# Two-layer decoder: expert rows spread over all units, one routing tile, three gate/up banks, packed last half units, new order

## What was changed

The hidden rows of the experts are dealt out anew: each of the first 22 units holds eight rows of every expert, so one tile of routing weights (`crs`, its second half for the shared expert) serves all units. It is made by four float32 matmuls per batch, written to bank K[3] and evicted once. The `expand` matrix, its load, its matmuls and the bfloat16 split are gone. The logits go to K[3], gate and up rotate over three banks, a unit's down product follows three units later, and the hidden ring has four places, the weight ring six. The last unit of both feed-forward blocks, which is at most half full, has gate and up columns packed in one 128-column weight, and works on 64 rows. The gate/up of the first three units stands ahead of the routing phase `br3` in the order of the back, the filler matmuls before `br3` in the last batch are dropped, and all four order tables are new.

```diff
-MW_RING = 5
+MW_RING = 6
+HID_RING = 4
+HALF = P // 2
...
-BACK = ["bq1", "bq2", "bq3"] + BMAX[:9] + ["bn0"] + BMAX[9:] + BG[:1] + ["bn1"] + BG[1:] + ["ba1", "ba2", "br1", "br2", "br3"] + BE + ["bout"]
...
-AFTER_PE = {"load": 2, "qkv": 1, "at1": 1, "at2": 2, "at3": 1, "at4": 2, "at5": 1, "at6": 1, "at7": 7, "oa": 2, "ob":
-            4, "xa": 1, "xb": 1, "xc": 3, "xd": 5, "fa1": 2, "fa3": 1, "fg0": 1, "fg1": 1, "fg2": 2, "fg4": 1, "fg5":
-            1, "fd1": 1, "fd2": 1, "fd3": 2, "m1": 1, "m2": 2, "m5": 1, "d1": 1, "d2": 2, "d3": 1, "d4": 1, "s3": 2,
-            "s4": 1, "s5": 3, "s6": 1, "s7": 2, "s8": 1, "s9": 2, "s10": 1, "s11": 1, "s12": 1}
...
+BACK = ["bq1", "bq2", "bq3"] + BMAX[:9] + ["bn0"] + BMAX[9:] + BG[:1] + ["bn1"] + BG[1:] + ["ba1", "ba2", "br1", "br2"] + BE[:3] + ["br3"] + BE[3:] + ["bout"]
...
+AFTER_PE = {"load": 2, "qkv": 1, "at1": 1, "at3": 2, "at4": 2, "at5": 2, "at6": 1, "at7": 7, "oa": 2, "ob": 5, "xa":
+            1, "xb": 1, "xc": 3, "xd": 3, "fa1": 1, "fa2": 1, "fa3": 1, "fg0": 1, "fg1": 1, "fg2": 1, "fg4": 1, "fg5":
+            1, "fd1": 1, "fd2": 2, "fd3": 2, "m1": 2, "m2": 2, "m4": 2, "d2": 1, "d3": 1, "d4": 1, "s0": 1, "s1": 1,
+            "s3": 2, "s5": 1, "s6": 3, "s7": 1, "s8": 1, "s9": 2, "s10": 2, "s11": 1, "s12": 1}
...
-IDLE_LAST = {"bq3": 11, "bn0": 4, "br1": 9, "br3": 10}
+IDLE_LAST = {"bq3": 11, "bn0": 4, "br1": 9}
...
-        expand = sb("expand", [P, MT1 * P], BF16)
...
-        cb = sb("cb", [P, TT, 32])
-        cbr = sb("cbr", [P, TT, 32])
-        cp = sb("cp", [P, TT, 96], BF16)
-        c_t = sb("c_t", [P, S], BF16)
-        crs = ao[:, 0:4, :].rearrange("p (r m) n -> p r m n", r=2)
-        thg, hraw = ao[:, 4:6, :], ao[:, 6:8, :]
-        spare = sb("spare", [P, (KT + 3) * S])
+        cb = sb("cb", [P, TT, E1 + 1])
+        cbx = sb("cbx", [P, TT, P])
+        crs = ao[:, 0:2, :]
+        thg, hraw = ao[:, 2:5, :], ao[:, 5:8, :]
+        spare = sb("spare", [P, (KT + HID_RING) * S])
         x5t = spare[:, 0:KT * S].rearrange("p (k t) -> p k t", k=KT)
-        hid1 = spare[:, KT * S:(KT + 3) * S].rearrange("p (r t) -> p r t", r=3)
+        hid1 = spare[:, KT * S:].rearrange("p (r t) -> p r t", r=HID_RING)
...
-            sp.dma_start(expand[:, :].bitcast(mybir.dt.int32), ins["expand"]).then_inc(weights_in, 16)
...
                     m = BE.index(ph)
-                    pool.wait_ge(*ab.at(f"cr{m // 2}", b))
+                    if m == 0:
+                        pool.wait_ge(*ab.at("crs", b))
                     pool.wait_ge(*db.at(f"gu{m}", b))
-                    if m >= 3:
-                        pool.wait_ge(*pb.at(f"down{m - 3}", b))
-                    g.tensor_tensor(hid1[:, m % 3, :], hraw[:, m % 2, :], crs[:, (m // 2) % 2, m % 2, :], ALU.mult)\
+                    if m >= HID_RING:
+                        pool.wait_ge(*pb.at(f"down{m - HID_RING}", b))
+                    r = P if m < MT1 - 1 else HALF
+                    g.tensor_tensor(hid1[0:r, m % HID_RING, :], hraw[0:r, m % 3, :], crs[0:r, int(m >= MTE), :],
+                                    ALU.mult)\
                         .then_inc(gb.step(f"hid{m}"), 1)
...
                 if ph == "br3":
-                    act.wait_ge(*pb.at("c_t", b))
-                    copy(c_t[0:96, :], halfword(K[2])[0:96, 0:S], ab, "c_t")
+                    act.wait_ge(*pb.at("route", b))
+                    copy(crs.rearrange("p m n -> p (m n)"), K[3][:, :], ab, "crs", scale=0.5)
                 if ph in BE:
                     m = BE.index(ph)
-                    p = m // 2
                     act.wait_ge(*pb.at(f"gu{m}", b))
-                    if m >= 2:
-                        act.wait_ge(*db.at(f"gu{m - 2}", b))
-                    a.activation(thg[:, m % 2, :], K[m % 2][:, 0:S], ACT.Tanh, scale=0.5)\
+                    if m >= 3:
+                        act.wait_ge(*db.at(f"gu{m - 3}", b))
+                    r = P if m < MT1 - 1 else HALF
+                    a.activation(thg[0:r, m % 3, :], K[m % 3][0:r, 0:S], ACT.Tanh, scale=0.5)\
                         .then_inc(ab.step(f"th{m}"), 1)
-                    if m % 2 == 0:
-                        act.wait_ge(*pb.at(f"cr{p}", b))
-                        if p >= 2:
-                            act.wait_ge(*gb.at(f"hid{2 * p - 3}", b))
-                        copy(crs[:, p % 2, :, :], two(K[2]), ab, f"cr{p}")
...
-                for u, w in enumerate((wgate, wup)):
+                for u, w in enumerate((wgate, wup) if m < MT0 - 1 else (wgate,)):
                     for k in range(KT):
                         mm(F[3 * (m % 2)][:, u * S:u * S + S], w[:, k, m * P:m * P + P], xt[:, k, :],
                            k == 0 and u == 0, False)
 
             def down0(m):
                 for t in range(TT):
-                    last = mm(F[1 + t][:, 0:FDN], hid0[:, m, t * P:t * P + P], wdown[:, m, :],
+                    r = P if m < MT0 - 1 else HALF
+                    last = mm(F[1 + t][:, 0:FDN], hid0[0:r, m, t * P:t * P + P], wdown[0:r, m, :],
                               m == 0, m == MT0 - 1)
...
             def expert_down(b, m):
                 pe.wait_ge(*gb.at(f"hid{m}", b))
                 for t in range(TT):
-                    last = mm(K[3][:, t * D:t * D + D], hid1[:, m % 3, t * P:t * P + P],
-                              mw[:, m % MW_RING, 2 * D:3 * D],
+                    r = P if m < MT1 - 1 else HALF
+                    last = mm(K[3][:, t * D:t * D + D], hid1[0:r, m % HID_RING, t * P:t * P + P],
+                              mw[0:r, m % MW_RING, 2 * D:3 * D],
                               m == 0 and t == 0, m == MT1 - 1)
                 last.then_inc(pb.step(f"down{m}"), 1)
 
                     pe.wait_ge(*ab.at("x5t", b))
                     for t in range(TT):
                         for k in range(KT):
-                            last = mm(two(K[1])[:, t, 0:E1 + 1], x5t[:, k, t * P:t * P + P], wr1[:, k, :],
+                            last = mm(two(K[3])[:, t, 0:E1 + 1], x5t[:, k, t * P:t * P + P], wr1[:, k, :],
                                       k == 0, k == KT - 1)
                     last.then_inc(pb.step("lg"), 1)
                 if ph == "br3":
-                    pe.wait_ge(*db.at("cp", b))
-                    hw = halfword(K[2])
-                    for t in range(TT):
-                        last = t_.transpose(hw[0:96, t * P:t * P + P], cp[:, t, :], ident_bf[:, :])
-                    last.then_inc(pb.step("c_t"), 1)
+                    for t in range(TT):
+                        pe.wait_ge(*db.at(f"cb{t}", b))
+                        mm(K[3][:, t * P:t * P + P], cbx[:, t, :], ident[:, :], True, True)
+                        last = mm(K[3][:, S + t * P:S + t * P + P], cb[:, t, E1:E1 + 1].to_broadcast([P, P]),
+                                  ident[:, :], True, True)
+                    last.then_inc(pb.step("route"), 1)
                 if ph in BE:
                     m = BE.index(ph)
-                    p, slot = m // 2, m % MW_RING
+                    slot = m % MW_RING
                     pe.wait_ge(mw_in[slot], b * (len(range(slot, MT1, MW_RING)) * 16) + (m // MW_RING) * 16 + 16)
-                    if m >= 2:
-                        pe.wait_ge(*db.at(f"gu{m - 2}", b))
-                    for u in range(2):
+                    if m >= 3:
+                        pe.wait_ge(*db.at(f"gu{m - 3}", b))
+                    for u in range(2 if m < MT1 - 1 else 1):
                         for k in range(KT):
                             c = u * D + k * P
-                            last = mm(K[m % 2][:, u * S:u * S + S], mw[:, slot, c:c + P], x5t[:, k, :],
+                            last = mm(K[m % 3][:, u * S:u * S + S], mw[:, slot, c:c + P], x5t[:, k, :],
                                       k == 0, k == KT - 1)
                     last.then_inc(pb.step(f"gu{m}"), 1)
-                    if m % 2 == 0:
-                        pe.wait_ge(*ab.at("c_t" if p == 0 else f"cr{p - 1}", b))
-                        for i in range(2):
-                            c = (m + i) * P
-                            last = mm(K[2][:, i * S:i * S + S], expand[:, c:c + P], c_t[:, :], True, True)
-                        last.then_inc(pb.step(f"cr{p}"), 1)
-                    if m >= 2:
-                        expert_down(b, m - 2)
+                    if m >= 3:
+                        expert_down(b, m - 3)
                 if ph == "bout":
-                    expert_down(b, MT1 - 2)
-                    expert_down(b, MT1 - 1)
+                    for m in range(MT1 - 3, MT1):
+                        expert_down(b, m)
...
                     m = FFN_G.index(ph)
                     bank = F[3 * (m % 2)]
                     dve.wait_ge(*af.at(f"tf{m}", b))
-                    v.scalar_tensor_tensor(ta[:, m % 2, :], tf[:, m % 2, :], 1.0, bank[:, 0:S], ALU.add, ALU.mult)\
-                        .then_inc(df.step(), 1)
-                    own(df, b)
```

(93 more changed lines are left out.)

## The program it belongs to

```python
def _L0_ffn_ref(x, W_router, W_gate, ...):      # DFF = 688, E = 8, TOP_K = 2, RANK = 8
    ...
    gate = x @ W_gate + _lora(x, sA_gate, sB_gate, scale) + _expert_lora(x, A_gate, B_gate, w, scale)
    up = x @ W_up + _lora(x, sA_up, sB_up, scale) + _expert_lora(x, A_up, B_up, w, scale)
    hidden = jax.nn.silu(gate) * up
    out = hidden @ W_down + ...

def _L1_ffn_ref(hidden_states, router_w, w_gate, ...):   # E, K = 16, 4; I_MOE, I_SH = 176, 704
    logits = h @ router_w.T
    probs = jax.nn.softmax(logits)
    top_vals, top_idx = jax.lax.top_k(probs, K)
    top_vals = top_vals / jnp.maximum(top_vals.sum(-1, keepdims=True), 1e-09)
    comb = zeros((N, E)).at[arange(N)[:, None], top_idx].add(top_vals)
    g = jnp.einsum('nh,ehi->eni', h, w_gate)
    u = jnp.einsum('nh,ehi->eni', h, w_up)
    y = jnp.einsum('eni,eih->enh', jax.nn.silu(g) * u, w_down)
    routed = jnp.einsum('enh,ne->nh', y, comb)
    shared = jax.nn.silu(h @ sh_gate) * (h @ sh_up) @ sh_down
    sg = jax.nn.sigmoid(h @ sh_gate_w)
    return routed + sg * shared

x = LN(x + L0_attn(x)); x = LN(x + L0_xattn(x, ctx)); x = LN(x + L0_ffn(x))
x = LN(x + L1_attn(x))     # Mamba block with a selective scan, 512 channels, 16 states
x = LN(x + L1_xattn(x, ctx)); x = LN(x + L1_ffn(x))
```

## The kernel as it stood

| what | value |
|---|---|
| median of 3 runs | 1056.65 us (1051.63 to 1058.42) |
| profiled execution, its own time | 1059.63 us |
| its span in the trace | 1057.6 us |
| TensorE matmul busy | 911.1 us (86%) |
| TensorE weight load busy | 677.4 us (64%) |
| VectorE busy | 667.9 us (63%) |
| ScalarE busy | 397.4 us (38%) |
| GpSimd busy | 355.7 us (34%) |
| granted TensorE clock, mean | 0.945 of full speed |

### Its profile

The page is one execution under the profiler, slowest core; times in us unless marked ns, Lnnn a source line. Parts: engine busy times, 40 slices in busy tenths (PEclk is TensorE's granted clock), DMA queues, the critical chain, the costliest instruction groups (busy, mean ns, idle before and its releaser), DMA issues.

```text
span 1057.6 us, 13492 instructions
## 1 busy us (share of the span) xinstructions
PE 911.1 (86%) x4791; PEld 677.4 (64%) x4816; DVE 667.9 (63%) x1436; ACT 397.4 (38%) x874; POOL 355.7 (34%) x395
## 2 busy tenths in 40 slices
PE   4887765989999898889899898889998897778997
PEld 3665443754787686744787786744786785425886
DVE  4242699794445879784555889775455889744333
ACT  4111554316125544326135543336125543243221
POOL 3301395120042775120043774210043774000322
PEclk9898878999899899999999999999899899779999
DMA  7023000002023230211024230220022130200442
GB/s 236 18 89 113 35 1 0 1 24 85 1 90 132 71 110 16 85 48 61 1 90 148 74 105 0 86 107 1 1 90 90 60 105 1 84 2 2 125 145 84
DMA packets 21765, 69.15 MB, mean 65 GB/s; under 512 B 2812, under 2 KB 4732, under 8 KB 20548
## 3 DMA queue, kind: packets, MB, share of 16 engines
q1 hardware_dynamic: 21444, 68.24, 19.7%
q10 hardware_dynamic: 256, 0.07, 0.0%
HBM read 67.18 MB, written 1.05 MB: 65 GB/s over the span
## 4 chain that ended last, share of the span: by engine, by line
PE 53%; DVE 25%; issue 9%; ACT 7%; POOL 2%; another core or an unknown queue 1%; DMA 1%; ACTq 0%; SPq 0%; DVEq 0%; POOLq 0%
PE B L771 27%; PE F L771 20%; DVE arena L1420 8%; DVE nmx L1497 4%; PE B L1058 3%; ACT big L733 2%; DVE arena L1432 1%; PE F L800 1%; DVE arena L1254 1%; ACT arena L565 1%; DMA ctx_t<-in_ctx_t 1%; DVE x L1224 1%; ACT F L689 1%; PE F L782 1%
## 5 line engine op out<-in xcount | busy, mean ns | idle before, releaser
L771 PE MATMUL B<-spare,mw 128*128 128x256 f32 x896 | 211.9, 379 | 0.0
L771 PEld LDWEIGHTS B<-spare,mw 128*128 128x128 f32 x896 | 168.9, 190 | 24.3 <-issue 1.2
L546 POOL TENSOR_TENSOR spare<-q_t 128x256 f32<-128x256 f32 x112 | 81.0, 727 | 232.8 <-DVE q_t L1570 191.9
L1420 DVE TENSOR_TENSOR_SCAN arena<-F,arena 128x512 f32<-128x512 f32 x128 | 149.5, 1207 | 9.0 <-POOL arena L456 6.6
L463 POOL TENSOR_TENSOR arena<-du,arena 128x1024 f32<-128x1024 f32 x60 | 140.5, 2355 | 23.5 <-PE F L771 21.9
L689 ACT ACTIVATE F<-delta,a_neg 128x255 f32<-128x255 f32 x256 | 110.3, 468 | 94.9 <-DVE arena L1420 94.9
L771 PE MATMUL B<-mw,spare 128*128 128x256 f32 x448 | 114.9, 380 | 0.6 <-POOL spare L546 0.6
L771 PE MATMUL F<-arena,ident 128*128 128x256 f32 x400 | 111.2, 424 | 1.1 <-ACT arena L565 1.0
L1565 DVE SCALAR_TENSOR_TENSOR q_t<-q_t,B 128x256 f32<-128x256 f32 x112 | 46.9, 419 | 99.8 <-ACT q_t L755 99.4
L755 ACT ACTIVATE q_t<-B 128x256 f32<-128x256 f32 x112 | 42.6, 381 | 156.3 <-PE B L771 156.1
L771 PEld LDWEIGHTS F<-arena,ident 128*128 128x128 f32 x400 | 81.8, 217 | 15.8 <-ACT arena L565 3.0
(11 more groups left out here) (231 smaller groups left out, 1398.0 us busy)
## 6 DMA issues: line engine op xcount, KB each, us to landing
mw<-in_w_moe SPq DMA_DIRECT2D x112, 384.0 KB, 3.1
room<-in_w_f SPq DMA_DIRECT2D x4, 2672.0 KB, 9.5
room<-in_w_l SPq DMA_DIRECT2D x4, 1280.0 KB, 5.8
w_m<-in_w_m SPq DMA_DIRECT2D x1, 2112.0 KB
x_tok<-in_x_tok SPq DMA_DIRECT2D x4, 256.0 KB, 6.0
x_t<-in_x_t SPq DMA_DIRECT2D x4, 256.0 KB, 6.3
y<-x SPq DMA_DIRECT2D x4, 256.0 KB, 2.1
expand<-in_expand SPq DMA_DIRECT2D x1, 896.0 KB
```

The lines of the kernel that those rows point to most:

```text
L546: g.tensor_tensor(hid1[:, m % 3, :], hraw[:, m % 2, :], crs[:, (m // 2) % 2, m % 2, :], ALU.mult)\
L771: return t_.matmul(dst, lhsT, rhs, start=start, stop=stop, skip_group_check=True)
L1420: v.tensor_tensor_scan(h, F[i][:, :], h, 0.0, ALU.mult, ALU.add)\
```

## Forecast, written ahead of the run

TensorE was taken to pace the expert stage, VectorE the scans. About 10 us in the last batch, 14 to 15 in the first three and 1 for layer 0 gave 25 to 26 off 1056.65: 1031 us, between 1016 and 1046.

## Timing with the edit

The kernel now needs 3.3% less time.

| | kernel before | changed kernel |
|---|---|---|
| median | 1054.51 us (4 runs, 1051.63 to 1058.42) | 1019.84 us (4 runs, 1012.39 to 1025.47) |
| profiled execution, its own time | 1059.63 us | 1012.39 us |
| its span | 1057.6 us | 1010.6 us |

The ratio of the changed kernel to the kernel before is 0.9665, with a 95% interval of 0.9612 to 0.9718: 34.7 us less. The median lies within the forecast range, and the change is larger than the 25 to 26 us of the forecast's sum.

A forecast was written before the change was run, and what follows sets the result against it.

The forecast's parts named there:

- Direction and bottleneck: Whole kernel: faster by over 1%, chance 0.87, because TensorE sets the pace in the expert stage.
- the expansion's matmuls: Expert stage: removing 28 matmuls per batch saves 5.3 us of TensorE each batch, 21.4 us over four batches.
- the window that it read, 600 to 660 us: Taken as steady stretch: TensorE busy 56.27 of 60 us beside VectorE's 51.48, as evidence that TensorE sets the pace.
- The last batch, 10 us: Last batch: expansion 5.3 us, half unit 0.9, less 1.0 for the route, plus 5 hidden; about 10 us, nearly certain.
- Hiding the softmax and top-4 behind three units: Last batch's routing: three units' gate/up, about 5 us of TensorE, fill the gap from 969.35 to 975.01 us, saving 5 us.
- the half unit: Last unit of the experts: packed gate/up saves 2 of 112 matmuls of 0.47 us, so 0.9 us per batch.
- the new route: Routing weights, each batch: four added 128-column float32 matmuls, 8 records of 0.12 us, cost 1.0 us.
- TensorE's removed work, about 6 us a batch: Each batch: expansion, half unit and layer 0's packing removed, route matmuls added; net about 6 us less TensorE.
- The scan stage is paced by VectorE: Scan stage: VectorE is busy 86% and TensorE waits 32.2 us for its product; over half of the units stay there.
- The steady gain of 14 to 15 us: First three batches' back work: 6 us each, 18 in all by TensorE's time, counted as 14 to 15 us.
- layer 0's packing: Layer 0: the same packing saves two matmuls of 0.52 us, 1.0 us; outside the overlap it gives 1 us.
- a chance to lose 10 us beyond that: Rival: gate/up units placed in the scans cost 10 us beyond steady savings, leaving 1057 us; chance 0.10 within 1%.

## Review

### Why the prediction was right, and where its sum fell short

**The main cause.** The change took 34.7 us off the kernel (ratio 0.9665, 0.9612 to 0.9718). Of a steady period, in which one batch's experts run beside the next batch's front, it took 8.0 us (233.5 to 225.5), or 24 us over three such periods, as an estimate; of the last batch's routing and experts, which run alone, 9.3 us (92.2 to 82.9). The periods' 8.0 us are two things of like size, lighter work and a new order. With the old order of phases kept whole and all else changed, the period was 230.0 us, about 1.0 of it from a lower granted clock in the feed-forward stage (0.98 and 70.9 us; in the next batch 1.00 and 69.9). So the lighter work gave 3.5 to 4.5 us, and the new order, its four tables together with the routing phase moved behind three units, the other 4.5 to 3.5. Neither part of the order works alone: with the old tables and the moved phase the period stayed at 230.0, and with the new tables and the routing phase first it was 232.3, mainly because TensorE stood 4.2 us in one wait for the routing weights.

**Direction and bottleneck: right.** The prediction took TensorE as what paces the expert stage. In the last batch that held to the end: the changed kernel's TensorE was busy 73.00 of 73.00 us of the experts, and the expansion's matmuls put back alone made this 75.9. For the steady stretch its evidence was weak, since the window that it read, 600 to 660 us, lies almost wholly in the scan stage; in the feed-forward stage of the kernel before TensorE was busy 68.19 of 72.50 us.

**The last batch, 10 us: the total right, its terms only in part.** It lost 9.3. Hiding the softmax and top-4 behind three units was put at 5 us; moving the phase back lengthened routing and experts together by 4.3. The removed work was put at 5.2 us (5.3 for the expansion's matmuls, 0.9 for the half unit, less 1.0 for the new route) and gave 5.0 (92.2 to 87.2 with the old order kept), but the expansion's part of it was 2.9 and not 5.3. Small gains that the prediction didn't count made up for most of that: TensorE's wait of 0.6 us within the experts went, and the routing stretch became 0.3 us shorter in the old order, where 1.0 us had been added for the route. That the total came so close is in part luck.

**TensorE's removed work, about 6 us a batch: too large.** The expansion was priced at 5.3 us a batch from its group's busy time, 21.4 us over 112 matmuls, or 0.19 us each. Put back alone, its matmuls cost 0.10 us each in the last batch, 2.9 us, and about 1.9 us in a steady period. A record in the trace runs longer than the pace of the engine: these matmuls last 0.27 us each, and the next one starts 0.11 us later, so a group's busy time takes in time that its neighbours use too. The Trainium skill, "TensorE: Matmul & The Clock Gate", section "Wait — 56ns, not 53.3ns?", states that matmuls that follow each other at full clock start N ÷ 2.4 GHz + about 2.5 ns apart; by it, as an estimate, 256 columns take 0.109 us, and this case's 0.11 between starts, at a granted clock of 1.00, agrees. The last unit's packing was priced in the same way at 0.9 us, and there the price stands: it removes four float32 records, which start 0.216 us apart in the last batch, so 0.86 us as an estimate; it was not run alone.

**The scan stage is paced by VectorE: right in the main.** That stage lost 0.8 of 78.2 us, with VectorE busy 69.74 of 77.40, and part of this can be the granted clock, 0.96 before and 0.98 after. TensorE's time isn't free there, though: with the expansion's matmuls put back the stage took 78.0 us at full clock, against 77.2 at 0.98 without them.

**The steady gain of 14 to 15 us: the step that failed.** It was 24. The prediction counted TensorE's work alone, cut it for the scan stage, and gave the new order only a chance to lose 10 us beyond that. In fact the lighter work, layer 0's packing included, brought 10.5 to 13.5 us over three periods, somewhat less than counted, and the order 10.5 to 13.5 us, counted as nothing. So the forecast's total fell into its range although a term of about half the steady gain was missing. The prediction did not count the third bank either. With the routing phase behind three units and the old tables, going back to two banks cost 2.1 us a period and 1.9 us in the last batch, because TensorE then had to wait, 1.3 and 1.6 us in one piece, for a product that VectorE makes only after the softmax and top-4. The third bank is part of what hides the routing. The Trainium skill, "Perfetto Trace Analysis", section "Matmuls", advises that independent matmul groups rotate through different PSUM banks so that evacuation overlaps the next group; the trace agrees in this place, where the wait is gone with three banks.

**What stays open.** Start-up: the first projection began 2.8 us earlier in the changed kernel's trace (14.0 to 11.2), but a kernel without the removed load also began at 14.5, so this can't be put down to the load. How the lighter work's 3.5 to 4.5 us a period splits was not fully separated: the expansion's matmuls are 1.9 of it, measured under the new order; the packing, ScalarE's missing evictions and the third bank in the old order were not run alone. Nor is the clock's share of the 34.7 us known: the changed kernel's four runs had a mean granted clock of 0.949 to 0.960, the kernel before 0.937 to 0.953 in the runs timed beside the experiments. Two executions that both had 0.949 spanned 1050.7 us before and 1023.7 changed, 27.0 apart, less than the 33 us that the stages of the two traces add up to. These runs don't tell why.

### What to carry to other kernels

Price a removed group of short matmuls by the pace at which matmuls start in a stretch that TensorE fills, not by the group's busy time; here that would have said 0.11 us and not 0.19. Where two streams of work are interleaved by a table, the table can be worth as much as the work, as here: TensorE was idle 22.7 us of a period of 233.5, with the old tables and the lighter work 21.5 to 22.5 of that were left, and the whole new order brought it to 19.3. So a new order should be priced against the idle time of the pacing engine, in both directions, and not put at nothing. A latency chain such as softmax and top-k can be hidden by work that doesn't need its result, but tables fitted to that order lose more than they gave when it is undone (232.3 us against 230.0). Moving work ahead of such a chain needs buffers for all of it: with two banks for three units TensorE waited 1.6 us before the third.

### What the runs showed of the hardware

A start-up transfer of 64 KB, issued at 4.3 us behind the same loads, landed 6.8 and 10.2 us later in two kernels and let the first projection begin at 11.2 us in the changed kernel and at 14.5 us in the one that differs from it in its order tables alone. Medians of kernels of this length move with the granted clock: four runs of the changed kernel lay between 1012.39 and 1025.47 us, and of two of them the one at a mean clock of 0.960 spanned 1010.6 us and the one at 0.951 spanned 1022.9 us. With the old tables the feed-forward stage took 69.9 us at a granted clock of 1.00 and 70.9 at 0.98, where TensorE ran for 3.4 us at 1.2 GHz and the rest at 2.4. Stretches with the same granted clock, by contrast, repeat to 0.1 us: the steady period was 225.5 us in two kernels with the same steady work, and the last batch's routing and experts 82.9 us in two.
